# A transformer block on one core: waits in the expert layer made finer, the turn of maxima and half projections moved to the ends of pairs

## The edit

In the expert layer, VectorE signals `f_read` as soon as a step's banks are read, TensorE waits for this instead of the finished hidden, and the low part of the step before is made ahead of the wait for the combine rows. The pieces of the next batch's convolution and layer norm stand one step later. ScalarE waits for the last store ahead of the fourth projection instead of the first. In attention the turn stands at the end of pair 1 instead of at the head of pair 2, and each of the four later projections is cut into two halves of 512 columns, at the ends of eight pairs from (5, 1) to (7, 0); ScalarE copies a half ahead of the next pair's exponential, and the stack loads of units 8 and 9 wait for the second half of their keys.

```diff
@@ -79,7 +79,8 @@
 
 
 AHEAD = NT + 4
-PROJ_BESIDE = ((5, 1), (5, 2), (5, 3), (6, 0))
+PROJ_BESIDE = ((5, 1), (5, 2), (5, 3), (6, 0), (6, 1), (6, 2), (6, 3), (7, 0))
+TURN_AT = (2 * NT - AHEAD) // 2 - 1
 
 
 BACK_BANK = (0, 1, 4, 5)
@@ -93,13 +94,15 @@
     beside = {}
     for u in range(UNITS):
         for pair in range(PAIRS):
-            beside[u, pair] = [("turn", u + 1)] if 2 * pair == 2 * NT - AHEAD and u + 1 < UNITS else []
+            beside[u, pair] = []
             for kt in (2 * pair, 2 * pair + 1):
                 n = u * NT + kt + AHEAD
                 if n < UNITS * NT:
                     beside[u, pair].append(("score", *divmod(n, NT)))
+            if pair == TURN_AT and u + 1 < UNITS:
+                beside[u, pair].append(("turn", u + 1))
             if (u, pair) in PROJ_BESIDE:
-                beside[u, pair].append(("proj", 4 + PROJ_BESIDE.index((u, pair))))
+                beside[u, pair].append(("part", *divmod(PROJ_BESIDE.index((u, pair)), 2)))
     return before, beside
 
 
@@ -108,12 +111,13 @@
 RING_AT = {item: n for n, item in enumerate(RING)}
 SLOT_USES = [len(range(s, UNITS, NST)) for s in range(NST)]
 STACK_DMAS, AUX_DMAS = 5, 2
-DVE_STEPS = 144
+PROJ_STEPS = 4 + len(PROJ_BESIDE)
+DVE_STEPS = 128
 RECIP_AT, HEAD_AT = (4, 5), 6
 RECIPS = len(RECIP_AT)
 FIRST_STEPS = 10
 NORM_AT = (UNITS - 1, 0)
-TOKENS_AT, RESIDUAL_AT = 6, 14
+TOKENS_AT, RESIDUAL_AT = 7, 15
 
 
 def build(nc, x, w_split, w_full, out):
@@ -220,6 +224,7 @@
         cb_in = [sem(f"combine_in{e}") for e in range(1, NE)]
         l_copied, l_stat, l_norm = sem("ln1_copied"), sem("ln1_stats"), sem("ln1_normed")
         res_in = sem("residual_in")
+        f_read = sem("ffn_read")
         f_full, f_th, f_hid, f_hi, f_lo, f_down, f_out = (
             sem("ffn_filled"), sem("ffn_tanh"), sem("ffn_hidden"), sem("ffn_hidden_hi"), sem("ffn_hidden_lo"), sem("ffn_down"), sem("ffn_out"))
 
@@ -256,6 +261,9 @@
                         if u < 2:
 
                             sp.wait_ge(ring_free, b * len(RING) + RING_AT["proj", t] + 1)
+                        elif u in (NT, NT + 1) and t == 2 * m + 1:
+
+                            sp.wait_ge(ring_free, b * len(RING) + RING_AT["part", t, 1] + 1)
                         elif u >= NST and t == 2 * m:
 
                             sp.wait_ge(st_full, b * 2 * UNITS * NT + (u - NST + 1) * 2 * NT)
@@ -433,22 +441,34 @@
                         cols = slice((k // 2) * HALF, (k // 2 + 1) * HALF)
                         nc.scalar.activation(xh[:, k % 2, cols], ps[:, BACK_BANK[k], :], ACT.Copy).then_inc(back_hi, 1)
 
-                def project(n):
-
-                    g, t = divmod(n, 4)
-                    act.wait_ge(ring_full, b * len(RING) + RING_AT["proj", n] + 1)
+                def project(t):
+
+                    act.wait_ge(ring_full, b * len(RING) + RING_AT["proj", t] + 1)
                     dst = stage[:, 0, t, :].bitcast(F32R)
-                    src = wide(RING_AT["proj", n] % 2).rearrange("p h n -> p (h n)")
+                    src = wide(RING_AT["proj", t] % 2).rearrange("p h n -> p (h n)")
                     if t % 2 == 0:
                         ins = nc.scalar.activation(dst, src, ACT.Copy, scale=SCALE)
                     else:
                         ins = nc.scalar.activation(dst, src, ACT.Identity,
-                                                   bias=vec((V_K1B, V_K2B)[t // 2] + g))
+                                                   bias=vec((V_K1B, V_K2B)[t // 2]))
                     ins.then_inc(proj_hi, 1)
 
-
-                act.wait_ge(y_out[1], b * 16 + 16)
+                def project_part(t, half):
+
+                    act.wait_ge(ring_full, b * len(RING) + RING_AT["part", t, half] + 1)
+                    dst = stage[:, 0, t, half * HALF:(half + 1) * HALF].bitcast(F32R)
+                    src = wide(RING_AT["part", t, half] % 2)[:, 0, :]
+                    if t % 2 == 0:
+                        ins = nc.scalar.activation(dst, src, ACT.Copy, scale=SCALE)
+                    else:
+                        ins = nc.scalar.activation(dst, src, ACT.Identity, bias=vec((V_K1B, V_K2B)[t // 2] + 1))
+                    ins.then_inc(proj_hi, 1)
+
+
                 for t in range(4):
+                    if t == 3:
+
+                        act.wait_ge(y_out[1], b * 16 + 16)
                     project(t)
                 for k in range(4):
                     act.wait_ge(v_full, b * 4 + k + 1)
@@ -459,6 +479,14 @@
                 for u in range(UNITS):
                     for kt in range(NT):
                         k = u * NT + kt
+                        for item in BESIDE.get(divmod(k // 2 - 1, PAIRS), []) if kt % 2 == 0 else []:
+                            if item[0] == "part":
+                                if item[1:] == (0, 0):
+
+                                    for s in range(NST):
+                                        done = len(range(s, 8, NST))
+                                        act.wait_ge(stack_in[s], (b * SLOT_USES[s] + done) * STACK_DMAS * 16)
+                                project_part(*item[1:])
                         if k >= NP:
                             act.wait_ge(pv_done, b * UNITS * NT + k - NP + 1)
                             if k == NP or adds(k - NP) > adds(k - NP - 1):
@@ -468,14 +496,6 @@
                             act.wait_ge(st_full, b * 2 * UNITS * NT + 2 * k + half + 1)
                             nc.scalar.activation(probs[:, k % NP, half * HALF:(half + 1) * HALF],
                                                  ps[:, 4 + half, :], ACT.Exp).then_inc(p_ready, 1)
-                        for item in BESIDE[u, kt // 2] if kt % 2 == 0 else []:
-                            if item[0] == "proj":
-                                if item[1] == 4:
-
-                                    for s in range(NST):
-                                        done = len(range(s, 8, NST))
-                                        act.wait_ge(stack_in[s], (b * SLOT_USES[s] + done) * STACK_DMAS * 16)
-                                project(item[1])
                 def norm_coefficients(t):
 
                     act.wait_ge(g_var, b * CT + t + 1)
@@ -528,7 +548,7 @@
                                              ACT.Copy).then_inc(cb_row, 1)
                     if i and not last_one:
                         hidden_hi(i - 1)
-                    if i == 2:
+                    if i == 3:
                         conv_exp(b + 1)
                     if i == 3:
 
@@ -705,12 +725,15 @@
                     n = RING_AT[item]
                     dve.wait_ge(ring_full, b * len(RING) + n + 1)
                     flat_in = wide(n % 2).rearrange("p h n -> p (h n)")
-                    if item[0] == "proj":
-
-                        t = item[1] % 4
-                        dve.wait_ge(proj_hi, b * 8 + item[1] + 1)
-                        dst, hi = stage[:, 1, t, :].bitcast(F32R), stage[:, 0, t, :]
-                        bias = vec((V_K1B, V_K2B)[t // 2] + item[1] // 4)
+                    if item[0] in ("proj", "part"):
+
+                        t, cols = item[1], slice(0, N)
+                        if item[0] == "part":
+                            cols = slice(item[2] * HALF, (item[2] + 1) * HALF)
+                            flat_in = wide(n % 2)[:, 0, :]
+                        dve.wait_ge(proj_hi, b * PROJ_STEPS + (4 + 2 * t + item[2] if item[0] == "part" else t) + 1)
+                        dst, hi = stage[:, 1, t, cols].bitcast(F32R), stage[:, 0, t, cols]
+                        bias = vec((V_K1B, V_K2B)[t // 2] + (item[0] == "part"))
                         v.scalar_tensor_tensor(dst, flat_in, SCALE if t % 2 == 0 else bias, hi,
                                                ALU.mult if t % 2 == 0 else ALU.add,
                                                ALU.subtract).then_inc(ring_free, 1)
@@ -909,14 +932,14 @@
                     half, e = divmod(i, NE)
                     if i == 0:
                         conv_q(b + 1)
-                    if i == 2:
+                    if i == 3:
                         conv_max(b + 1)
-                    if i == 3:
+                    if i == 4:
                         conv_probs(b + 1)
-                    if i == 4:
+                    if i == 5:
                         conv_wo(b + 1)
-                    if i in (5, 6):
-                        residual(b + 1, i - 5)
+                    if i in (6, 7):
+                        residual(b + 1, i - 6)
                     if i in (TOKENS_AT + 1, TOKENS_AT + 3):
                         token_statistics(b + 1, i > TOKENS_AT + 1)
                     if i == TOKENS_AT + 3:
@@ -940,10 +963,13 @@
                         v.scalar_tensor_tensor(hid[:, i % 2, :], gu, 0.5, ps[:, bank + 1, :],
                                                ALU.mult, ALU.mult).then_inc(f_hid, 1)
                     else:
```

(35 more changed lines are left out.)

## The computation

```python
x = conv_ref(x, ...)                      # x: (16, 256, 32, 32), attention over 32 channels, then + x
t = to_tokens(x)                          # (16, 1024, 256)
t = t + attn_ref(layernorm(t), ...)       # 8 heads of 32, two softmaxes per head
t = t + ffn_ref(layernorm(t), ...)        # a shared expert and 8 routed ones
x = from_tokens(t)

def attn_ref(x, ...):                     # ln and scale as shown
    q1, k1 = heads(x @ Q1_w.T), heads(x @ K1_w.T + K1_b)
    q2, k2 = heads(x @ Q2_w.T), heads(x @ K2_w.T + K2_b)
    v = heads(x @ V_w.T)
    a1, a2 = softmax(q1 @ k1.T / hd**0.5), softmax(q2 @ k2.T / hd**0.5)
    o = (a1 - lam * a2) @ v               # per head, 1024 x 1024 scores
    return groupnorm(o) @ out_w.T + out_b

def ffn_ref(x, ...):
    shared = silu(x @ shared_gate) * (x @ shared_up) @ shared_down
    combine = top 2 of softmax(x @ router), zero elsewhere      # (n, 8)
    y = einsum("enh,ehd->end", silu(x @ W_gate) * (x @ W_up), W_down)
    return shared + einsum("ne,end->nd", combine, y)
```

## Baseline

| | before |
|---|---|
| median of 3 runs | 6506.77 us (6503.57 to 6521.11) |
| profiled execution | 6524.84 us, its span 6523.0 us |
| mean granted TensorE clock | 0.967 |
| TensorE busy | 6003.1 us (92%) |
| VectorE busy | 4646.7 us (71%) |
| ScalarE busy | 3210.6 us (49%) |
| GpSimd busy | 3092.4 us (47%) |
| chain that ended last | PE 83%, DVE 8%, ACT 3%, issue 3%, DMA 3% |

### Profiler output for the unedited kernel

One profiled execution on the slowest core, in us unless ns is written; L12 is line 12 of the kernel. 1 busy time (PEld: TensorE's weight loads), 2 busy tenths in 40 slices (PEclk: granted clock), 3 DMA queues, 4 the chain that ended last, 5 costly groups with the idle time before them and its releaser, 6 DMA issues.

```text
span 6523.0 us, 126318 instructions
## 1 busy us (share of the span) xinstructions
PE 6003.1 (92%) x41264; PEld 3838.7 (59%) x41264; DVE 4646.7 (71%) x6455; ACT 3210.6 (49%) x5660; POOL 3092.4 (47%) x1382
## 2 busy tenths in 40 slices
PE   6989999899998999999999999999999999999998
PEld 4565565655656556565565655656565565655656
DVE  5767777677776777767767676676767767677676
ACT  4545545354453544535445354453544535445454
POOL 3716537064370744707347073471724617256271
PEclk8999999999999999999999999999999999999999
DMA  2212222122222212222122221222212222121221
GB/s 72 54 47 53 56 49 49 55 50 53 51 46 57 53 52 48 45 56 53 52 49 47 57 55 51 50 47 54 57 46 50 48 58 54 45 55 47 59 55 43
DMA packets 148341, 339.10 MB, mean 52 GB/s; under 512 B 38224, under 2 KB 60880, under 8 KB 139216
## 3 DMA queue, kind: packets, MB, share of 16 engines
q1 hardware_dynamic: 147664, 330.38, 20.8%
HBM read 90.49 MB, written 17.30 MB: 17 GB/s over the span
## 4 chain that ended last, share of the span: by engine, by line
PE 83%; DVE 8%; ACT 3%; issue 3%; DMA 3%; DVEq 0%; SPq 0%; ACTq 0%
PE psum L1185 19%; PE psum L971 17%; PE psum L1137 15%; PE psum L1116 14%; PE psum L1240 6%; PE psum L1144 5%; DVE minus_max L719 2%; PE psum L1209 2%; ACT probs L469 1%; PE psum L1164 1%; PE psum L1020 1%; DMA y_dram<-stage 1%; DVE max_rows L728 1%; DVE max_rows L729 1%; DMA prob_sums<-combine_rows_dram 1%
## 5 line engine op out<-in xcount | busy, mean ns | idle before, releaser
L346 POOL TENSOR_TENSOR prob_sums<-probs 128x1024 f32<-128x1024 f32 x752 | 1794.4, 2386 | 3199.8 <-ACT probs L469 2914.0
L469 ACT ACTIVATE probs<-psum 128x512 f32<-128x512 f32 x4096 | 2223.4, 595 | 1453.3 <-PE psum L1185 1442.3
L719 DVE TENSOR_REDUCE minus_max<-psum 128x1 f32<-128x1024 f32 x2048 | 2423.2, 1209 | 408.0 <-PE psum L1116 400.3
L1185 PE MATMUL psum<-stack 98*128 98x512 f32 x4096 | 1488.0, 441 | 43.8 <-ACT probs L469 41.7
L1116 PE MATMUL psum<-stack 96*128 96x512 f32 x4096 | 1248.5, 414 | 103.0 <-DVE max_rows L729 66.2
L346 POOL TENSOR_TENSOR prob_sums<-prob_sums,probs 128x1024 f32<-128x1024 f32 x512 | 1219.8, 2382 | 101.5 <-ACT probs L469 62.4
L1185 PEld LDWEIGHTS psum<-stack 98*128 98x128 f32 x4096 | 709.0, 191 | 739.3 <-ACT probs L469 480.7
L1137 PE MATMUL psum<-probs,v_tokens 128*32 128x256 f32 x16384 | 1114.0, 388 | 0.0
L1116 PEld LDWEIGHTS psum<-stack 96*128 96x128 f32 x4096 | 730.3, 193 | 403.2 <-DVE max_rows L729 171.2
L971 PE MATMUL psum<-act_hi,w_hi 128*128 128x512 f32 x1730 | 715.4, 414 | 125.6 <-DVE minus_max L719 48.1
L1137 PEld LDWEIGHTS psum<-probs,v_tokens 128*32 128x32 f32 x16384 | 429.2, 109 | 469.5 <-issue 292.3
(11 more groups left out here) (152 smaller groups left out, 4600.1 us busy)
## 6 DMA issues: line engine op xcount, KB each, us to landing
stack<-stage SPq DMA_DIRECT2D x1024, 128.0 KB, 3.0
stack<-stage SPq DMA_DIRECT2D x256, 256.0 KB, 3.1
prob_sums<-combine_rows_dram SPq DMA_DIRECT2D x128, 256.0 KB, 3.8
stage<-combine_rows_dram SPq DMA_DIRECT2D x128, 256.0 KB, 4.2
x_tile<-x_dram SPq DMA_DIRECT2D x17, 1024.0 KB, 4.9
x_tile<-o_head SPq DMA_DIRECT2D x512, 32.0 KB, 1.9
stack<-max_rows SPq DMA_DIRECT2D x512, 4.0 KB
y_dram<-residual SPq DMA_DIRECT2D x16, 512.0 KB, 4.5
```

The lines of the kernel that those rows point to most:

```text
L346: nc.gpsimd.tensor_tensor(total, first, probs[:, k % NP, :], ALU.add).then_inc(sum_pool, 1)
L469: nc.scalar.activation(probs[:, k % NP, half * HALF:(half + 1) * HALF], ps[:, 4 + half, :], ACT.Exp).then_inc(p_ready, 1)
L719: v.tensor_reduce(nm[:, u % 2, q:q + 1], flat_in, AX.X, ALU.max, negate=True).then_inc(ring_free, 1)
L1185: mm(ps[:, 4 + half, :], stack[0:KS, s, 1, kt * P:(kt + 1) * P], stack[0:KS, s, 0, half * HALF:(half + 1) * HALF], start=True, stop=True). ...
```

## On the chip

Change in run time: -2.5%.

The changed kernel takes 6346.28 us (median of 4 runs, 6343.51 to 6357.49) against 6508.99 us for the kernel before (4 runs): a ratio of 0.9751, 95% interval 0.9732 to 0.9769. That is 162.7 us less, 10.2 us for each of the 16 batches. The profiled executions show 6341.7 and 6523.0 us of span.

The account below looks back on a forecast made before the run. TensorE, busy 92% of the span, was taken to set the pace. Terms 70 + 35 + 55 + 30 - 40 = 150 us took 6507 to 6357 us, stated as 6365, range 6290 to 6450.

Parts of the forecast that it names:

- the low part: Expert layer: made ahead of the combine-row wait, it lets down 0 start at once; with gate release 70 us gained.
- the last store: Before the projections: only the fourth still waits for the last output, so 35 of 38.6 us are gained.
- the turn: Attention: at the end of a pair its copies hide behind the next first product; 55 of 66.2 us gained.
- the half projections: Attention: halves cut TensorE's 48.1 us of waits on the maxima beside projections; 30 us gained.
- the pause costs clock: Expert layer: idle TensorE also lost clock, the gate step after the wait taking 3.50 us, a later one 2.78.
- The early release of the gate banks: Expert layer: gates go on once their banks are read; counted inside the layer's 70 us, without a size of its own.
- the late stacks: Attention, units 8 and 9: stacks load only after the last half projections; 2.5 us a batch, 40 us lost.

## Review

### Why the prediction was right, and which of its terms were not

The prediction was 6365 us with a range of 6290 to 6450; 6346 us was measured. It took TensorE, busy 92% of the span, as the engine that sets the pace, so that a wait taken from it counts nearly in full unless another takes its place. That held for the low part and the last store. It did not hold for the turn, and it was misapplied to the half projections, where new waits outgrew the old ones. The costs below are of kernels with one point put back, each told by its ratio to the kernel before measured beside it, and uncertain by about 15 us.

**The main cause is the place of the low part in the expert layer.** In each batch the first down product had waited 4.9 us (77.7 us in 16) for the low part of hidden 0, the first expert's, which VectorE made only after hidden 1, and hidden 1 needs the combine rows, whose transfers take 1.8 and 3.2 us. The changed kernel makes the low part first: the first down product then runs during the transfers, and 0.5 us of waiting is left at the second. With this one order put back the kernel took 6438.65 us, a ratio of 0.987 instead of 0.975: 76 us of the 163. The prediction had 70 us for the layer; with the whole layer put back as it was before the loss was 88 us.

**It was also right that the pause costs clock.** TensorE stood still for 4.8 us and then had a granted clock of 0.50 for the next 4 us, its lower level of 1.2 GHz; in the changed kernel the clock is 1.00 throughout this stretch. With the low part put back, 76 / 16 = 4.8 us are lost per batch: 3.0 are the listed wait, and 1.7 show as slower work between the first down product and the last (79.6 us instead of 78.0). The mean granted clock fell from 0.981 to 0.972. The Trainium skill, "TensorE: Matmul & The Clock Gate", section "What's actually happening", says that throttled is the default state and that activity releases the throttle. The trace agrees: 0.50 behind the 4.8 us without work, 0.88 in the 4 us of work after that, and then 1.00.

**The early release of the gate banks is worth little.** The prediction counted it with the low part, as one step that lets the gates go on. With the gates waiting for the finished hidden again the kernel took 6357.67 us, a ratio of 0.974, not told apart from the changed kernel's 0.975. A wait of 1.2 us a batch came up at the third gate step, but it is spent ahead of a down product that in the changed kernel waits 0.5 us itself, and behind it the granted clock is still 1.00. The 0.7 us a batch left between the two, 12 us, show in the trace as a longer way from the first down product to the last (78.7 instead of 78.0 us). The pieces of the next batch, moved by one step, show nothing beyond the uncertainty either: with banks, pieces and low part undone together the loss was 12 us more than with the low part alone.

**The last store: right mechanism, slightly small.** ScalarE now waits for the store ahead of the fourth projection only. 35 us were predicted, most of TensorE's 38.6 us behind these copies, and putting the wait back cost 44 us: it took 6402.6 us, a ratio of 0.982. A wait of 36.8 us returned with it, and 19.3 us of the second score of a batch behind the fourth projection; against that, the changed kernel pays some 20 us at the first score of each batch, 1.2 us each, for the stack that is now the last to come. The prediction had neither of these two, and that they cancel is luck.

**The turn: right sign, too large.** The step was that the 66 us of scores waiting for the turn's copies become 55 us of gain, hidden behind the next product. Putting the turn back cost 40 us (6396.48 us, a ratio of 0.981). The wait of 0.3 us a unit does go, but a unit became only 0.17 us shorter (14.34 to 14.18 us). That VectorE keeps the rest is read from the traces and not tested by a run of its own: from the first maximum of pair 2 it works for 9 us without a pause, into the next unit, and its share of the chain that ended last is 14% in the changed kernel but 9% with the turn put back. The Trainium skill, "Perfetto Trace Analysis", section "Optimization Strategy", says that a kernel can have several regimes, in which the most-contended engine changes over time. The trace agrees, even inside attention: in every second of the later units of a batch (looked at in two batches), the chain goes through VectorE's maxima and reciprocals for some 7 us behind the turn, and mostly through TensorE otherwise.

**The half projections: this step failed.** The prediction had them save 30 us of the 48 us that projections waited for maxima, and had the late stacks cost 40 us. With whole projections, all else as changed, the kernel took 6328.73 us, a ratio of 0.971 instead of 0.975: 28 us less. The halves cost more in themselves: the score behind each half needs the slot that ScalarE and then VectorE must first empty, and 8 such waits of 0.55 us a batch replaced 4 of 0.9 us, 16 us lost where 30 were to be gained. The prediction had no term for these waits. The late stack was oversized: by the waits it is 1.0 us a batch for unit 9 and none for unit 8, about 16 us. The net of the two, -10 us in the prediction, is -28 us.

Put together, the expert layer (+18) and the store (+9) gave more than predicted, the turn (-15) and the projections (-18) less: 150 us become 144, and the measured gain was 163. That the errors nearly cancel is chance. The other 19 us are not assigned by the runs, each of which undoes one group; they are within what the intervals allow.

### What to carry to other kernels

In a program that an engine runs in order, look for work whose operands are ready but that stands behind a wait for a transfer: moving one operation of VectorE ahead of such a wait was worth 76 of the 163 us, more than any other point of the change. Price a wait on the pacing engine at its length plus the slower clock after a pause of several microseconds, and expect less than its length back where another engine has no pauses of its own. Splitting a block into halves doubles the number of hand-overs; count those before counting what each half hides.

### What the runs showed that was not expected

Pauses of TensorE at the same place in the expert layer, with the granted clock in the windows behind them: 4.8 us brought 0.50, 3.4 us brought 0.57, and 1.3 us left it at 1.00:

```profile
2341.00:2345.00 4.00, 2.98 (x26) 1.92 (x24) 0.47 (x1) 0.60 (x1) 0.00 (x0) 1.00 0.48 180
2345.00:2349.00 4.00, 3.73 (x16) 3.08 (x17) 2.90 (x7) 1.28 (x3) 0.00 (x0) 1.00 0.89 285
```

These two windows are of the kernel whose gates wait for the finished hidden. The short wait could not be told from nothing in the kernel's time and cost 0.7 us a batch by the trace; the wait of 3.4 us cost 4.8 us a batch. The price of waiting is not proportional to its length. The other surprise is that undoing part of a faster kernel made it faster still: with whole projections it stands at a ratio of 0.9708 (0.9694 to 0.9721), below the changed kernel's 0.9751 (0.9732 to 0.9769).
